# Two attentions in a decoder kernel: when weights are loaded, and in which loop the output products stand

### What does this kernel compute?

```python
# layer 0: 16 heads of 32
q = (x @ Wq.T).reshape(B, T, NH, hd).transpose(0, 2, 1, 3)   # k, v alike
att = einsum('bhtd,bhsd->bhts', q, k) / sqrt(hd) + causal_mask
z = einsum('bhts,bhsd->bhtd', softmax(att), v)
x = x + z.transpose(0, 2, 1, 3).reshape(B, T, D) @ Wo.T
# layer 1: 32 query heads of 64 in 8 groups, rotary on q and k, RMS norm ahead
y = einsum('bsm,cm->bsc', rmsnorm(x), w_in)
attn = softmax(where(causal, einsum('bghsd,bgxpd->bghsp', rope(q), rope(k)) * 64 ** -0.5, -inf))
o = einsum('bghsp,bgxpd->bghsd', attn, v)
y = x + einsum('bsc,mc->bsm', o, w_out)
```

### Which lines change?

For layer 0 (no rotary) `FILL` spreads the eight output products over four loops, two to each, and puts the transpose of values last in its loop; the weights of keys and of the query are cut in the same loops as before, those of values in loop 5 and not 4, those of the output in loop 6 and not 5; and SP issues the four loads 3, 4, 2 and 2 loops ahead of the cut, where it was 1. For layer 1 the projection of the first query tile (tile 3) trades places with the pair of output products ahead of it, in both halves of a step, and the loads stay one loop ahead.

```diff
         if rotary is None:
             self.FIRST = [[("P", K, 0)], [("P", 0, 0)], [("P", V, 0)], [("T", 0)]]
-            self.FILL = [[("P", K, 1)], [("P", 0, 1)], [("P", V, 1)], [("T", 1)] + [("O", g, -1) for g in range(TT, NT)],
-                         [("P", K, 0, 1)], [("P", 0, 0, 1)], [("P", V, 0, 1)],
-                         [("T", 0, 1)] + [("O", g) for g in range(TT)]]
-            self.SPLIT = {2: (K, 1), 3: (0, 1), 4: (V, 1), 5: (self.wt, 0)}
+            self.FILL = [[("P", K, 1), ("O", 2, -1), ("O", 3, -1)], [("P", 0, 1)], [("P", V, 1)],
+                         [("O", 4, -1), ("O", 5, -1), ("T", 1)],
+                         [("P", K, 0, 1), ("O", 6, -1), ("O", 7, -1)], [("P", 0, 0, 1)], [("P", V, 0, 1)],
+                         [("O", 0), ("O", 1), ("T", 0, 1)]]
+            self.SPLIT = {2: (K, 1), 3: (0, 1), 5: (V, 1), 6: (self.wt, 0)}
+            self.LEAD = {K: 3, 0: 4, V: 2, self.wt: 2}
         else:
             self.FIRST = [[("P", K, 0)], [("P", 3, 0)], [("P", V, 0)], [("T", 0), ("P", 0, 0)]]
             self.FILL = [[("P", 1, 0)], [("P", 2, 0)], [("P", K, 1)], [("O", 4, -1), ("O", 5, -1)],
-                         [("O", 6, -1), ("O", 7, -1)], [("P", 3, 1)], [("P", V, 1)], [("T", 1), ("P", 0, 1)],
-                         [("P", 1, 1)], [("P", 2, 1)], [("P", K, 0, 1)], [("O", 0), ("O", 1)], [("O", 2), ("O", 3)],
-                         [("P", 3, 0, 1)], [("P", V, 0, 1)], [("T", 0, 1), ("P", 0, 0, 1)]]
+                         [("P", 3, 1)], [("O", 6, -1), ("O", 7, -1)], [("P", V, 1)], [("T", 1), ("P", 0, 1)],
+                         [("P", 1, 1)], [("P", 2, 1)], [("P", K, 0, 1)], [("O", 0), ("O", 1)], [("P", 3, 0, 1)],
+                         [("O", 2), ("O", 3)], [("P", V, 0, 1)], [("T", 0, 1), ("P", 0, 0, 1)]]
...
+            self.LEAD = {}
...
+        self.loads = {}
+        for m in [self.begin - 1] + list(self.loops):
+            for x in self.split(m):
+                self.loads.setdefault(m - (self.LEAD.get(x[1], 1) if m >= 0 else 1), []).append(x)
...
         for m in self.loops:
-            for x in self.split(m + 1):
+            for x in self.loads.get(m, []):
                 self._load(x)
```

### What did one profiled run look like?

How to read it: one execution, slowest core, us unless ns; L and a number is a source line. 1 busy time by engine, 2 the same in 40 slices (tenths; PEclk the granted TensorE clock), 3 DMA queues, 4 the chain that set the end, 5 groups by cost and what they waited for, 6 DMA issues and landing times. The chain is left out here.

```text
span 2134.7 us, 30662 instructions
## 1 busy us (share of the span) xinstructions
PE 1889.3 (89%) x10274; PEld 1632.2 (76%) x10274; DVE 1129.9 (53%) x2767; ACT 788.8 (37%) x2029; POOL 967.3 (45%) x926
## 2 busy tenths in 40 slices
PE   5788979878999999899569999999998999897896
PEld 4676867657899898799447888888877788785795
DVE  4555685437333333235746666666665656455344
ACT  2554643231222222121146556565553423212231
POOL 2332341248782759813736546455453101006584
PEclk8899999999999999899789999999999999789998
DMA  2434531025663446431533333233321110002565
GB/s 88 134 110 137 159 135 67 1 88 203 230 203 120 154 161 220 157 118 51 157 77 91 85 85 101 60 89 83 79 66 46 60 45 1 20 1 96 174 205 195
DMA packets 102630, 232.33 MB, mean 109 GB/s; under 512 B 18752, under 2 KB 19008, under 8 KB 99408
## 3 DMA queue, kind: packets, MB, share of 16 engines
q1 hardware_dynamic: 82736, 144.89, 22.8%
q0 software_dynamic: 19744, 85.47, 12.1%
HBM read 126.23 MB, written 57.93 MB: 86 GB/s over the span
## 5 line engine op out<-in xcount | busy, mean ns | idle before, releaser
L631 POOL TENSOR_SCALAR a_E<-a_E,a_inv 128x128 f32<-128x128 f32 (+3 forms) x384 | 218.9, 588 | 278.1 <-DVE a_inv L752 278.1
L149 PE MATMUL bank<-f_UH,f_XH 128*128 x596 | 202.2, 339 | 19.8 <-POOL f_UL L161 14.8
L664 ACT ACTIVATE a_E<-a_E,a_top 128x512 f32<-128x512 f32 (+3 forms) x384 | 211.1, 567 | 8.4 <-DVE a_top L746 8.3
L746 DVE CUSTOM_DVE_ANT_0 a_E<-a_causal,bank 128x512 f32<-128x512 bf16 (+3 forms) x384 | 164.2, 482 | 73.3 <-PE bank L897 45.9
L149 PE MATMUL bank<-f_UH,f_XL 128*128 x596 | 194.6, 327 | 0.0
L149 PE MATMUL bank<-f_UL,f_XH 128*128 x596 | 194.6, 326 | 0.0
L656 ACT ACTIVATE a_PHL<-bank 128x512 fp32r<-128x512 f32 (+1 forms) x288 | 131.2, 528 | 156.0 <-PE bank L913 156.0
L149 PE MATMUL bank<-a_PHL,a_VH 128*128 128x512 f32 (+3 forms) x768 | 186.7, 332 | 0.3 <-DVE a_QL L161 0.3
L161 DVE TENSOR_TENSOR a_PHL<-bank,a_PHL 128x512 fp32r<-128x512 f32 (+1 forms) x288 | 153.8, 587 | 29.7 <-ACT a_PHL L656 29.6
L1603 DVE TENSOR_TENSOR f_gate<-bank,f_gate 128x352 f32<-128x352 f32 x79 | 41.3, 523 | 215.9 <-PE bank L149 215.9
L149 PEld LDWEIGHTS bank<-a_PHL,a_VH 128*128 128x128 f32 x768 | 140.3, 196 | 16.3 <-DVE a_QL L161 0.6
(11 more groups left out here) (389 smaller groups left out, 4976.2 us busy)
## 6 DMA issues: line engine op xcount, KB each, us to landing
f_uraw<-f_up POOLq DMA_DIRECT2D x18, 1408.0 KB, 6.5
f_xb<-table SPq DMA_DIRECT2D x86, 256.0 KB, 3.1
table<-f_ob SPq DMA_DIRECT2D x86, 256.0 KB, 2.3
table<-a_zeros SPq DMA_DIRECT2D x31, 512.0 KB, 4.3
f_draw<-f_down POOLq DMA_DIRECT2D x27, 512.0 KB, 4.5
a_g<-a_f SPq DMA_DIRECT2D x160, 64.0 KB, 2.0
a_raw<-a_qkv SPq DMA_DIRECT2D x36, 256.0 KB, 3.1
f_uraw<-f_up POOLq DMA_DIRECT2D x9, 704.0 KB, 4.8
```

The source lines that it names most:

```text
L149: m = pe.matmul(out, a, b, start=first and i == 0 and j == 0, stop=last and i == n - 1 and j == 2, skip_group_check=not check)
L631: e.tensor_scalar(self.E[sl][:, a], self.E[sl][:, a], self.inv[:, sl, i:i + 1], 0.0, ALU.mult, ALU.add).then_inc(*self.s_nrm.up(N, m - 1, i))
L664: x = e.activation(E, E, ACT.Exp, scale=-1.0, bias=self.top[:, sl, i:i + 1], accum_out=self.total[:, sl, i:i + 1])
L746: e.tensor_tensor_reduce(self.E[sl][:, self.E_AT[i]:self.E_AT[i] + w], self.causal[:, T - w:T], bank[:, off:off + w], -1.0, HUGE, ALU.add, ...
```

### How fast was the old version?

| | us |
|---|---|
| median of 3 runs | 2130.75 (2122.9 to 2133.69) |
| profiled execution | 2136.04, span 2134.7 |
| PE busy in the span | 1889.3 (89%) |
| DVE busy | 1129.9 (53%) |
| ACT busy | 788.8 (37%) |
| POOL busy | 967.3 (45%) |

### What was expected?

TensorE was taken to set the first attention's pace while fed, broken by late weights and a bank ring. First attention 24 us, second 8 us: 2130.75 - 24 - 8 = 2099 us, range 2084 to 2116.

### Did it help?

New time over old: 0.9759, so faster.

The changed kernel takes 2075.49 us (median of 4 runs, 2072.97 to 2082.2) against 2127.32 us for the kernel before (4 runs, 2122.9 to 2133.69): a ratio of 0.9759, 95% interval 0.9736 to 0.9783, so 51.3 us less by the ratio (46 to 56).

A forecast was written before the change was run, and what follows sets the result against it.

The forecast's parts named there:

- weights that arrive late: First attention, changes of step: weight loads issued one loop ahead keep ScalarE waiting 33.4 us in 6 waits at the copy.
- a ring of banks that makes TensorE wait: First attention: transpose and four output products share four banks; TensorE waits 21.3 us for VectorE to empty the transpose's bank.
- the size of the first attention's gain: First attention: removing both causes was expected to win 24 of the 27 us lost.
- the loss in the first attention: First attention, three worst 20 us stretches: 10.5, 9.4 and 7.2 us lost against 18.6 us of full-speed work, 27 in all.
- two products a loop, transpose last: First attention: this order removes the wait for the transpose's bank; no price of its own within the 24 us.
- weights arrive early enough, and ScalarE's wait vanishes: First attention: loads issued two to four loops early, into buffers free by then, remove the 33.4 us wait; not priced separately.
- Projecting the first query tile one loop earlier: Second attention: four loops ahead of use instead of three mends one of two late tiles per half step, about 8 us.
- ScalarE's new wait in the second attention is hidden: Second attention: ScalarE waits for the last output product before overwriting its weights; slack was expected to hide this.
- The way to a slower kernel that the prediction drew: ScalarE's new wait reaches TensorE at three changes of step, some 6 us each; first attention's stall only moves: 2145 us; slower 0.03.
- The clock: First attention, three worst stretches: part of the 27 us is lost through a clock that stands lower where TensorE idles.

### Why was the prediction wrong, and where it was right?

The prediction was 2099 us, range 2084 to 2116; measured were 2075.49. The direction was right, and so were both mechanisms in the first attention, weights that arrive late and a ring of banks that makes TensorE wait. The step that failed is the size of the first attention's gain: 24 us forecast, about 41 us measured (52.0 us for the whole change less 10.9 us for the second attention's part alone), 44.1 us between the two traces.

**What fell: the loss in the first attention.** The prediction measured full-speed work as busy time times granted clock. It took the stretch from 80 to 120 us of the kernel before as the rate of an undisturbed TensorE, 18.6 us of full-speed work in 20 us, and counted losses against it in the three worst stretches only (from 60, 120 and 200 us, 20 us each): 27 us, 24 of them to be won. But the stretch taken as the rate had the fault in it. Between 95.8 and 105.0 us lies a loop with four output products behind the transpose, 9.2 us long, in which TensorE stands 1.94 us at the fourth product. The timeline of the kernel before there:

```profile
97.55 0.60 PE L861 MATMUL bank<-ident,a_f 128*128 128x128 f32 x4
...
101.31 0.88 DVE L160 SCALAR_TENSOR_TENSOR a_VL<-bank,a_VH 128x128 fp32r<-128x128 f32 x4 [0.77 <-ACT a_VH L708]
102.11 2.47 DVE L814 TENSOR_TENSOR X<-bank,X 128x512 f32<-128x512 f32 x4
102.25 0.50 PE L149 MATMUL bank<-a_WH,a_QH 128*128 128x512 f32 x1 [1.94 <-DVE a_VL L160]
```

The transpose took its bank at 97.55; the fourth product, four places on in a ring of four, needs the same bank and waits until VectorE has emptied it. Once both causes are away, TensorE is busy 19.97 to 20.00 of every 20 us at a clock of 1.00, from 80 to 240 us. With that rate and all stretches counted, the same method comes near the measured gain. Of the ten stretches of 20 us from 60 to 260 us of the kernel before, those that start at 60, 80, 100, 120 and 200 us hold 12.56 x 0.70, 20.00 x 0.96, 18.06 x 1.00, 12.05 x 0.82 and 14.32 x 0.83 us. The other five (stretch, length; busy of PE, PEld, DVE, ACT, POOL; clock; DMA share, GB/s):

```profile
140.00:160.00 20.00, 20.00 (x113) 17.78 (x112) 12.53 (x41) 11.04 (x31) 8.00 (x13) 0.93 0.20 54
160.00:180.00 20.00, 18.09 (x98) 15.78 (x97) 11.24 (x35) 10.46 (x35) 4.82 (x10) 0.91 0.40 131
180.00:200.00 20.00, 17.06 (x101) 14.49 (x100) 9.85 (x35) 9.07 (x26) 5.63 (x10) 1.00 0.54 150
...
220.00:240.00 20.00, 18.05 (x99) 15.52 (x98) 12.80 (x40) 12.04 (x39) 7.44 (x13) 0.96 0.82 259
240.00:260.00 20.00, 20.00 (x115) 17.83 (x114) 11.33 (x38) 12.16 (x36) 6.19 (x12) 0.95 0.36 107
```

Busy time times clock over all ten sums to 156.3 us, so 43.7 of 200 us were lost: 29.4 in the three worst stretches, and 14.3 in the seven that the prediction did not count. The changed kernel still loses 7.6 us at the first change of step (20 - 14.90 x 0.83), which leaves 36 us, near what the starts of the jobs say: from the first job to the 28th (which starts at 260.8 us before, 221.0 after) 39.3 us were won, and 4.3 more from there to the next normalization, in a stretch that the prediction had not looked at.

**The main cause of the result.** Two faults in the first attention, of about equal size. Late weights: with the early loads alone the kernel took 2108.28 us and gained 24.1 (ratio 0.9887), and the two longest loops, in which ScalarE stood at a copy of weights, fell from 19.1 and 18.7 us to 9.2 and 10.1. A ring of four banks that comes round to the transpose's bank: with the products rearranged alone, two to a loop and the transpose last, cuts and loads left in their old loops, it took 2105.64 us and gained 23.8 (ratio 0.9888), though ScalarE still waited 30.4 us for weights. The third part is the second attention, 10.9 us alone (ratio 0.9949). They sum to 58.8 us, the whole change gives 52.0 in the run beside them: the two faults of the first attention overlap by some 7 us. The intervals of the times would allow no overlap, but the loops of the first attention show it too: 237.8 us before, 213.3 with the early loads alone, 214.9 with the products alone, 199.3 and 196.4 in the two traces with both, so 24.5 and 22.9 apart and 38.5 or 41.4 together. The change with both also cuts two of the weights a loop later; that part was not run apart from the rest beside early loads. A late ScalarE also empties the transpose's bank late: with early loads alone TensorE's wait for that bank fell from 21.3 to 11.6 us.

**Right, but not priced apart: two products a loop, transpose last.** The prediction named both halves together and gave neither a price. The order does most: with four products in a loop but the transpose last, and all else as changed, the kernel took 2083.15 us (ratio 0.9778), the changed kernel 2078.35 (ratio 0.9756), and no wait for the bank of the transpose (21.3 us before, 11.6 us with the early loads alone) was left.

**Right: weights arrive early enough, and ScalarE's wait vanishes.** In the changed kernel no such wait is left in the first attention. The longer lead does not do this alone: with the early loads and nothing else 9.4 of 33.4 us of waits stayed, all at the weights of values, whose buffer comes free too late for the old cut. The prediction did not see what the moved cuts and the lead do for each other: the change moves two cuts one loop later, and with loads one loop ahead that by itself costs 23 us (ratio 0.9994 with moved cuts, 0.9888 without), because the output's weights then queue on SP behind one projection's moves.

**Right in kind, perhaps too small: the second attention.** Projecting the first query tile one loop earlier was to give 8 us; with that part alone the kernel gained 10.9 us (6 to 15), and the loops of this attention fell from 516.2 to 500.1 us. TensorE's wait for moved tiles about halved, from 21.5 to 11.7 us.

**Nearly right: ScalarE's new wait in the second attention is hidden.** This is the wait for the last output product ahead of the copy of new weights. It came, 21.9 us in 3 waits, one for each change of step, and 2.4 us of it reach TensorE: the loop after it takes 7.9 us where it took 7.1. The way to a slower kernel that the prediction drew, with 6 us at each, did not open. Its 2145 us is also not an exact sum: three times 6 us on 2130.75 us make 2149 us, or 2141 us with the 8 us won.

**The clock.** The prediction put part of the loss on a clock that stands lower where TensorE idles. The rows bear it out: from 60 to 80 us TensorE was busy 12.56 us at 0.70 before and 14.90 at 0.83 after, and from 80 to 100 us 20.00 us at 0.96 before and at 1.00 after. In the timeline of the changed kernel, behind a wait of 4.31 us that ends at 67.65, matmuls of one form (128 x 512) read

```profile
70.98 0.78 PE L149 MATMUL bank<-YH,a_WH 128*128 128x512 f32 x1
71.55 0.63 PE L149 MATMUL bank<-YL,a_WH 128*128 128x512 f32 x1
71.98 0.63 PE L149 MATMUL bank<-YH,a_WL 128*128 128x512 f32 x1
...
73.31 0.39 PE L149 MATMUL bank<-YH,a_WH 128*128 128x512 f32 x1
73.55 0.39 PE L149 MATMUL bank<-YL,a_WH 128*128 128x512 f32 x1
```

The same work takes 0.63 us and is started every 0.43 us at first, then takes 0.39 us and is started every 0.24 us: the lower level, then the upper. The Trainium skill, page "TensorE: Matmul & The Clock Gate", section "What's actually happening", puts it so: "the default state is throttled, and activity releases the throttle." The trace agrees with it here. So a wait removed can be worth more than its length: of the 43.7 us lost from 60 to 260 us in the kernel before, TensorE was idle for 29.8, and the other 13.9 are the lower clock while it was busy. A sum of waits alone would have been too small a forecast here.

### What carries over to other kernels?

Before a stretch is used as the undisturbed rate, list its loops and see that none has the fault in it, and count the loss in every stretch; an engine at full clock and fully busy is the rate to measure against. When several results go round a small ring of banks, put last in the loop the one whose bank is held longest: here the transpose's was held from 97.55 to 102.19 us. Where one engine issues all transfers in program order, put its loads ahead of the long runs of small moves, and a change that moves where data is used must move where it is loaded.

### What did the runs show of the hardware?

SP needs about 0.62 us to issue one move of 64 KB: the twelve of one projection took 205.08 to 212.56 us. A load of 256 KB that landed in about 3.7 us (median) in the kernel before took up to 10.1 us when it was issued right behind two transfers of 1024 KB of context; its issue is at 214.65 us and the copy that waited for it at 224.74. That the large transfers are what slowed it was read from the order alone and not tested.
